# Graph network of seven message passes: one-hots of four tiles by three broadcast operations, the first quarter of the records stored alone, small loads later

## The diff under test

Three parts. VectorE makes the one-hots of a unit in three operations on broadcast operands instead of twelve. The store of the records is cut in three, with a semaphore of its own for the first quarter, which the first gather waits for. ScalarE copies the weights into the records first of all; its weight loads come behind that, the edge loads move to SyncE inside the group loop, and the turning of `gcn_w` moves from ahead of the loop into groups 1 and 2.

```diff
             per = SPAN // ROW
-            for first in (0, 64):
-                sp.dma_start(rec_d[first * per:(first + 64) * per, :].rearrange("(p i) n -> p i n", i=per),
+            for first, count, done in ((0, 32, "records_begun"), (32, 48, "scratch_out"), (80, 48, "scratch_out")):
+                sp.dma_start(rec_d[first * per:(first + count) * per, :].rearrange("(p i) n -> p i n", i=per),
                              bass.AP(tensor=rec_e[:, :, :].tensor, offset=first * RECROWS * 3 * ROW,
-                                     ap=[[RECROWS * 3 * ROW, 64], [3 * ROW, per], [1, 3 * SLOT]]))\
-                  .then_inc(sem("scratch_out"), 16)
-            load_span(sp, t65_h, A["edge_type_65"], "edges_in")
+                                     ap=[[RECROWS * 3 * ROW, count], [3 * ROW, per], [1, 3 * SLOT]]))\
+                  .then_inc(sem(done), 16)
...
+            edge_tiles = [(dst_i, A["dst"]), (src_i, A["src"]), (edge_w, A["edge_weight"]),
+                          (t65_i, A["edge_type_65"]), (t8_i, A["edge_type_8"])]
...
+                if g == 1:
+                    load_span(sp, t65_h, A["edge_type_65"], "edges_in")
+                if 2 <= g < 2 + len(edge_tiles):
+                    load_edges(sp, *edge_tiles[g - 2], "edges_in")
...
+            pool.wait_ge(sem("records_begun"), 16)
+            gather_records(0)
             pool.wait_ge(sem("scratch_out"), 48)
-            for c in range(NBATCH):
+            for c in range(1, NBATCH):
                 gather_records(c)
...
         def _(act):
+            act.sem_inc(sem("act_hot_done"), 1)
+            act.wait_ge(sem("halo_in"), 128)
+            act.activation(rec_e[:, :, 2 * ROW:3 * ROW], w_h[:, HALO:WIDE].rearrange("p (i e) -> p i e", e=ROW),
+                           ACT.Copy).then_inc(sem("w_taken"), 1)
             for tile, weight in small:
...
-            act.wait_ge(sem("pool_made"), 12)
-            load_edges(act, dst_i, A["dst"], "edges_in")
-            load_edges(act, src_i, A["src"], "edges_in")
-            for tile, name in ((edge_w, "edge_weight"), (t65_i, "edge_type_65"), (t8_i, "edge_type_8")):
-                load_edges(act, tile, A[name], "edges_in")
-            act.sem_inc(sem("act_hot_done"), 1)
-            act.wait_ge(sem("halo_in"), 128)
-            act.activation(rec_e[:, :, 2 * ROW:3 * ROW], w_h[:, HALO:WIDE].rearrange("p (i e) -> p i e", e=ROW),
-                           ACT.Copy).then_inc(sem("w_taken"), 1)
...
-                for t in range(min(UNIT_TILES, TILES - UNIT_TILES * u)):
-                    n = UNIT_TILES * u + t
-                    cell = fields[:, 1, n:n + 1]
-                    dve.tensor_scalar(src_hot[:, u % 2, t, :], iota_r[:, :], fields[:, 0, n:n + 1], None,
-                                      ALU.is_equal)
-                    dve.tensor_scalar(cell_hot[:, u % 2, t, 0:NQ], iota_q[:, :], cell, None, ALU.is_equal)
-                    last = dve.tensor_scalar(cell_hot[:, u % 2, t, NQ:2 * NQ], iota_q[:, :], cell,
-                                             fields[:, 2, n:n + 1], ALU.is_equal, ALU.mult)
-                last.then_inc(sem("cells"), 1)
+                n = min(UNIT_TILES, TILES - UNIT_TILES * u)
+                first = UNIT_TILES * u
+
+                def each(k, width):
+                    return fields[:, k, first:first + n].unsqueeze(2).to_broadcast([128, n, width])
+
+                plain = cell_hot[:, u % 2, 0:n, 0:NQ]
+                dve.tensor_tensor(plain, iota_q[:, :].unsqueeze(1).to_broadcast([128, n, NQ]), each(1, NQ),
+                                  ALU.is_equal).then_inc(sem("plain_cells"), 1)
+                dve.tensor_tensor(src_hot[:, u % 2, 0:n, :], iota_r[:, :].unsqueeze(1).to_broadcast([128, n, 128]),
+                                  each(0, 128), ALU.is_equal)
+                dve.wait_ge(sem("plain_cells"), u + 1)
+                dve.tensor_tensor(cell_hot[:, u % 2, 0:n, NQ:2 * NQ], plain, each(2, NQ), ALU.mult)\
+                   .then_inc(sem("cells"), 1)
```

More of the change, by code:

```diff
@@ L556, in _ @@
             sp.sem_inc(sem("stored"), 16)
+            edge_tiles = [(dst_i, A["dst"]), (src_i, A["src"]), (edge_w, A["edge_weight"]),
+                          (t65_i, A["edge_type_65"]), (t8_i, A["edge_type_8"])]
+            sp.wait_ge(sem("pool_made"), 12)
             for g in range(NDG):
@@ L799, in _ @@
             turn_x(0)
-            act.wait_ge(sem("gcn_w_turned"), 1)
-            act.activation(gcn_wt[:, :], post_ps[0:D, 0:D], ACT.Copy).then_inc(sem("gcn_wt_done"), 1)
-            act.wait_ge(sem("weights_in"), WEIGHTS)
             def copy_fields(c):
@@ L880, in _ @@
                     evict(u)
+                    if i == 3 and g == 1:
+                        act.wait_ge(sem("gcn_w_turned"), 1)
+                        act.activation(gcn_wt[:, :], post_ps[0:D, 0:D], ACT.Copy)\
+                           .then_inc(sem("gcn_wt_done"), 1)
                     if i == 3 and g >= 2:
@@ L1206, in _ @@
             turn_x(0, False)
-            pe.wait_ge(sem("weights_in"), WEIGHTS)
-            pe.transpose(post_ps[0:D, 0:D], gcn_w[:, :], ident[0:D, 0:D]).then_inc(sem("gcn_w_turned"), 1)
             def turn_fields(c):
@@ L1290, in turn_pair @@
                 last.then_inc(sem("pair_z_turned"), 1)
-            pe.wait_ge(sem("gcn_wt_done"), 1)
             turn_fields(0)
@@ L1299, in _ @@
                         agg(g - 1, 2 * (i - 2), min(NB, 2 * (i - 1)))
+                    if g == 1 and i == 2:
+                        pe.wait_ge(sem("weights_in"), WEIGHTS)
+                        pe.transpose(post_ps[0:D, 0:D], gcn_w[:, :], ident[0:D, 0:D])\
+                          .then_inc(sem("gcn_w_turned"), 1)
+                    if g == 2 and i == 2:
+                        pe.wait_ge(sem("gcn_wt_done"), 1)
                     if g >= 2 and i == 2:
@@ L1775, in _ @@
             dve.wait_ge(sem("x_fm_done"), XBANKS)
-            dve.wait_ge(sem("weights_in"), WEIGHTS)
             for g in range(NDG):
@@ L1798, in learn @@
                 if g == 0:
+                    dve.wait_ge(sem("records_begun"), 16)
                     dve.wait_ge(sem("scratch_out"), 48)
```

## The computation

```python
def gin_layer(x, src, dst, ew, w1, b1, w2, b2):
    msg = x[src] * ew[:, None]
    agg = jax.ops.segment_sum(msg, dst, num_segments=x.shape[0])
    h = agg + x
    h = jax.nn.relu(h @ w1 + b1)
    return h @ w2 + b2
...
edge_index = jnp.stack([src, dst])
x = _layernorm(x + _L0_gnn_ref(x, edge_index, edge_weight, ...), axis=-1)     # 3 GIN layers
x = _layernorm(x + _L1_gnn_ref(x, edge_index, edge_type_65, ...), axis=-1)    # 2 RGCN layers, 65 types
x = _layernorm(x + _L2_gnn_ref(x, edge_index, ...), axis=-1)                  # 1 GCN layer
x = _layernorm(x + _L3_gnn_ref(x, src, dst, edge_type_8, ...), axis=-1)       # encoder + 8 relations
```

## The kernel as it stood

| what | value |
|---|---|
| median of three runs | 2810.65 us (2808.41 to 2822.08) |
| the profiled execution's own time | 2819.33 us |
| its span in the profile | 2817.4 us |
| ScalarE's first weight load issued; first edge load issued | 0.82 us; 20.64 us |
| first one-hot | 72.40 us |
| last store of the build issued | 603.10 us |
| PE, DVE, ACT, POOL busy over the span | 68%, 55%, 19%, 43% |
| mean granted TensorE clock over the span | 0.787 |

### Its profile

One profiled execution on the slowest core, in us unless ns is written; L12 is line 12 of the kernel. 1 busy time (PEld: TensorE's weight loads), 2 busy tenths in 40 slices (PEclk: granted clock), 3 DMA queues, 4 the chain that ended last, 5 costly groups with the idle time before them and its releaser, 6 DMA issues.

```text
span 2817.4 us, 34323 instructions
## 1 busy us (share of the span) xinstructions
PE 1902.1 (68%) x10480; PEld 1207.0 (43%) x10480; DVE 1545.1 (55%) x5510; ACT 548.2 (19%) x1672; POOL 1203.8 (43%) x1287
## 2 busy tenths in 40 slices
PE   0787899776898965777777555555557855555554
PEld 0655566544555533444444333333335523333332
DVE  1999988957625554555556345555453324333342
ACT  0334434432213322212121100000001200000000
POOL 1000000000000017777777477777770057777775
PEclk9968766888899986989889767767678956676666
DMA  7223313259796982444444411111113511111111
GB/s 168 86 86 142 146 71 144 118 231 363 307 385 216 307 253 54 120 139 124 135 128 132 150 27 26 27 26 26 26 26 121 194 36 28 28 28 27 28 27 22
DMA packets 128381, 333.09 MB, mean 118 GB/s; under 512 B 75577, under 2 KB 82849, under 8 KB 108078
## 3 DMA queue, kind: packets, MB, share of 16 engines
q1 hardware_dynamic: 67728, 287.66, 28.6%
q0 software_dynamic: 40608, 42.35, 7.6%
q10 hardware_dynamic: 19921, 1.54, 0.5%
HBM read 154.83 MB, written 176.62 MB: 118 GB/s over the span
## 4 chain that ended last, share of the span: by engine, by line
POOL 40%; PE 18%; DVE 16%; issue 16%; DMA 6%; ACTq 1%; SPq 1%; ACT 1%; POOLq 0%; DVEq 0%
POOL msgs L748 40%; PE sum_ps L1252 6%; DVE cell_hot L1714 4%; DVE src_hot L1711 4%; PE tab_ps L1231 4%; DVE cell_hot L1713 3%; DMA table_t65a<-table_two 2%; DMA dense_w<-dense_w_d 2%; PE tab_ps L1359 1%; DMA records_d<-rec_e 1%; PE sum_ps L1598 1%; PE sum_ps L1359 1%; PE tab_ps L1574 1%; SPq L611 1%; DVE under_mark L1663 1%
## 5 line engine op out<-in xcount | busy, mean ns | idle before, releaser
L1422 PE MATMUL sum_ps<-hot,msgs 128*64 128x200 f32 x2496 | 725.9, 457 | 510.0 <-DMA msgs<-table_t,rows_now 214.4
L1422 PEld LDWEIGHTS sum_ps<-hot,msgs 128*64 128x64 f32 x2496 | 432.7, 185 | 750.0 <-DMA msgs<-table_t,rows_now 227.4
L748 POOL DMA_INDIRECT msgs<-table_t65a,rows_now x416 | 400.4, 963 | 730.2 <-DMA table_t65a<-table_blk 603.7
L748 POOL DMA_INDIRECT msgs<-table_t,rows_now x416 | 392.8, 944 | 285.0 <-DMA table_t<-table_blk 158.5
L748 POOL DMA_INDIRECT msgs<-table_t65b,rows_now x416 | 392.7, 944 | 157.7 <-issue 126.2
L1231 PE MATMUL tab_ps<-cell_hot,src_hot 64*128 64x100 f32 x2348 | 307.8, 356 | 90.9 <-DVE cell_hot L1714 90.8
L1231 PEld LDWEIGHTS tab_ps<-cell_hot,src_hot 64*128 64x128 f32 x2348 | 267.6, 255 | 177.5 <-DVE cell_hot L1714 148.4
L1971 DVE TENSOR_SCALAR hot<-aux_ps,rel_now,w_now 128x200 f32<-128x200 f32 x832 | 339.9, 474 | 2.8
L1714 DVE TENSOR_SCALAR cell_hot<-iota_q,fields 128x50 f32<-128x50 f32 x782 | 236.4, 302 | 0.0
L1711 DVE TENSOR_SCALAR src_hot<-iota_r,fields 128x128 f32<-128x128 f32 x782 | 217.7, 278 | 25.0 <-PE aux_ps L1231 15.4
L1985 DVE TENSOR_TENSOR acc<-acc,sum_ps 64x200 f32 (+1 forms) x78 | 27.5, 353 | 347.4 <-PE sum_ps L1422 341.5
(11 more groups left out here) (236 smaller groups left out, 2451.1 us busy)
## 6 DMA issues: line engine op xcount, KB each, us to landing
dense_w<-dense_w_d SPq DMA_DIRECT2D x24, 3200.0 KB, 12.7
dense_w_d<-dense_w SPq DMA_DIRECT2D x12, 3200.0 KB, 9.3
table_t65b<-table_blk SPq DMA_DIRECT2D x25, 924.0 KB
table_t65b<-table_blk SPq DMA_DIRECT2D x25, 896.0 KB
dense_c_d<-dense_c SPq DMA_DIRECT2D x12, 1600.0 KB, 14.2
cnt_in<-dense_c_d SPq DMA_DIRECT2D x12, 1600.0 KB, 7.3
table_t65a<-table_blk SPq DMA_DIRECT2D x13, 924.0 KB
table_t65a<-table_blk SPq DMA_DIRECT2D x13, 896.0 KB
```

Of the source, the lines that this page charges most:

```text
L748: pool.indirect_dma_start(out=msgs[:, u, j, :], out_offset=None, in_=table[:, :], in_offset=bass.IndirectOffsetOnAxis(ap=rows_now[:, u, j: ...
L1422: last = pe.matmul(sum_ps[u][0:D, 0:WIN], msgs[:, u, j, :], hot[:, u, j, :], start=(j == 0), stop=(j == TILE - 1))
```

## Expected

VectorE at full clock and TensorE at half were taken to bound the build, TensorE at either afterwards. Savings of 82 us (later groups), 14 us (group 0) and 33 us (start) sum to 129 us: 2685 us predicted, range 2635 to 2740.

## On the chip

Faster: a run takes 5.9% less time than it did.

The changed kernel takes 2647.71 us (median of four runs, 2644.6 to 2668.28) against 2816.36 us of the kernel before in the same comparison (2808.41 to 2834.07). The ratio is 0.9409, with a 95% interval from 0.9341 to 0.9476: 168.6 us less. The prediction was 2685 us, with a range of 2635 to 2740.

The account below looks back on a forecast made before the run.

Parts of the forecast that it names:

- Before, VectorE sets the pace at full clock and TensorE at half; after, TensorE at either: Dense build: VectorE's 2.23 us a unit paces full clock, TensorE's 2.9 us half clock; afterwards TensorE paces both.
- Three operations take 1.3 us a unit, from one of 416 columns at 0.59 us: VectorE one-hots in the build: 512, 200 and 200 columns take about 0.7, 0.3 and 0.3 us.
- A saving of 82 us in the groups behind the first: Build, 11.25 groups of 16 units: 36 us a group instead of 43.4 us, saving 82 us.
- The clock stays up as TensorE gets busier: Build: TensorE busier between the pauses should keep the granted clock at 0.8, against 0.76 before.
- Group 0 saves 14 us: First group of the build, which has no aggregation: saves about 14 us.
- The start saves 33 us: Before the build: weights copied at about 11 us, first one-hot at about 39 us instead of 72.40, 33 us earlier.
- The edge loads beside the stores are free: Build's group loop: edge loads beside the stores cost nothing, as DMA is only 0.31 busy there.
- The strongest way to a slower end, half clock through the whole stage: Build: denser matmuls hold half clock, 540 us instead of 488, for 2816 us in all; slower given 0.02.

## Review

### Why the prediction was right, and where its sizes were off

The main cause is VectorE's time per unit. Twelve operations on 912 columns took 2.23 us, three on the same 912 columns take 1.17 us, and TensorE, which needs 1.67 us a unit at full clock, sets the pace of the build in its place. The three operations alone, in the otherwise unchanged kernel, brought 141 us of the 168.6 us. With VectorE slowed down again to 2.20 us a unit in the otherwise changed kernel, only 29 us were left of the gain.

- **Before, VectorE sets the pace at full clock and TensorE at half; after, TensorE at either.** Right. At full clock VectorE had no idle time before; after, it is TensorE that is busy 7.97 of 8 us.
- **Three operations take 1.3 us a unit, from one of 416 columns at 0.59 us.** Right and a little high, and not for each operation: they were put at 0.7, 0.3 and 0.3 us and last 0.68, 0.36 and 0.36 us, but each starts before the recorded end of the one ahead of it, so that a unit takes 1.17 us. The Trainium skill, in "VectorE: DVE Perf Modes", section "The TRN2 errata — SBUF-src ops pay a fixed extra latency per instruction", gives (N + 151)/0.96 ns for a float32 `tensor_tensor` add of N columns, 691 ns for 512; for 200 columns that makes an estimate of 366 ns. The changed kernel's means are 681 ns and 364 ns, so the trace agrees. The trace also shows what the twelve operations cost: they compared no more columns than the three, and (2.23 - 1.17)/9 = 0.12 us more for each of the nine that are gone.
- **A saving of 82 us in the groups behind the first.** The mechanism was right and the size too small: 141.1 us, from 42.9 to 30.4 us a group. The forecast weighed 48 us a group at half clock with 31 us at full clock, for a clock of 0.8, which is half clock for 0.4 of the time: 36 us. Two terms were mis-sized. The 31 us were 28 us of matmuls and 3 us of pauses in every group; the 28 us were right (groups without a count took 27.6 us), but only three groups behind the first have a long count, and with the counts spread all of them took 27.7 us on average. And the clock was 0.93, half clock for 0.14 of the time. By the same weighing, 1/(0.14/48 + 0.86/31) = 32.6 us a group, and with 28 us at full clock 29.7 us, where 30.4 us were measured. So of the 63 us by which the groups came out shorter than the 405 us forecast for them, the clock made up about 38 us and the pace about 25 us.
- **The clock stays up as TensorE gets busier.** Right in direction and shown: the same kernel with VectorE at its old pace fell from 0.93 to 0.76, and with the counting pauses cut in three the clock stood at 1.00 throughout the groups behind the first, though not in the first. The Trainium skill, in "TensorE: Matmul & The Clock Gate", "Part 1: The HAM clock gate", says that idle time drops the array to half rate and sustained work brings it back. The trace agrees in that each of the three falls behind the first group came in or right behind a pause of TensorE of 3.9 to 4.7 us, and the clock came back with TensorE at work; it came back about 7, 10 and 30 us after it fell.
- **Group 0 saves 14 us.** Right: 15.3 us.
- **The start saves 33 us.** Too large: 19.5 us. The step that failed is that ScalarE's weight loads take 20 us to issue wherever they stand. Before, they took 19.8 us (0.82 to 20.6 us); behind the copy of the weights they took 36.8 us (9.0 to 45.8 us), and ScalarE was free at 45.8 us, not at 32 us. Six tiny loads of biases alone took 15.92 us to issue instead of 3.82 us, beside the store of the records. With these loads issued by SyncE behind the records, the six took 4.32 us and the first one-hot came at 36.2 us, earlier than the 39 us of the forecast; but a wait for the samples and a clock of 0.88 took most of that back. The first quarter of the records did land by 24.8 us, as forecast, but gathering them took 11.1 us, where it took 4.8 us before.
- **The edge loads beside the stores are free.** Not contradicted, and not tested by itself: the start part without the three operations gained 26 us, the later stages kept their length within 1.3 us, and groups of 27.6 us are the same length with and without an edge load in them.
- **The strongest way to a slower end, half clock through the whole stage.** It did not come: the clock of the build rose from 0.77 to 0.93.

The errors had opposite signs, 59 us too little from the groups and 13.5 us too much from the start. By the traces, whose spans differ by 174.6 us, they come to 45 us. The medians differ by 168.6 us only, and the kernel before came out at 2816.36 us, not at the 2810.65 us that the forecast started from, so 2685 us lay 37 us above the measured time. That the start's error took something off the groups' error is luck; the total is nearer to the truth than its largest term.

### What to carry to other kernels

Count operations, not only columns, when VectorE feeds a matmul: a loop over small tiles that compares each with its own scalar can often be one operation on broadcast operands, and here that cost nothing in columns. When a faster producer hands the pace to TensorE, the clock belongs in the sum: here a busier TensorE was granted 0.93 instead of 0.77. Then look for the few pauses that are left, as one of 4.7 us made a group up to 18 us longer here. Do not take the time that loads needed to issue in one place for the time they need in another: here it went from 19.8 to 36.8 us.

### What the runs showed that was not expected

- A single stretch of 4.66 us in which TensorE had no work was followed by 30 us at half clock with TensorE busy all the time; after two others in the same execution, of 4.65 and 3.85 us, the clock was at half for about 7 and 10 us. In runs with the three operations and the counts left whole, groups with such a count took 35.0 to 49.6 us. What decides the length of a bout stays open. The changed kernel's runs spread over 24 us (2644.6 to 2668.28 us) and those with the counts spread over 6 us (2612.25 to 2617.97 us); that the pauses make the scatter is not shown, as the kernel with VectorE slowed down has them too and spreads over 5 us (2791.71 to 2796.85 us).
- The count at 312 us in the changed kernel brought no fall of the clock, where those at 113, 186 and 250 us each did. It is a short one: its passes read 256 samples instead of 1536 and take 0.48 us each instead of 1.81 us, and TensorE had no pause over 0.7 us there.

```profile
311.88 0.47 DVE L1670 TENSOR_SCALAR_CACHE_REDUCE under_mark<-smp_b,below 128x256 bf16<-128x256 f32 x1
```

- Issuing six loads of 64 to 128 biases took ScalarE 3.82 us ahead of the records' store, and 15.9 to 17.1 us in the four runs in which ScalarE issued them beside it, with 5 MB of records in the queues. The issuing instruction itself, and not only the transfer, took longer there.
